# Cross-attention kernel: the opening stage by weight rows, and the batch loop written out

## What was changed

The opening stage goes row by row: as soon as a row of `w_k_ip` is split, PE runs the matmuls of all five key chunks with it, each chunk in a PSUM bank of its own; then the same with `w_v_ip` and four value parts. The image tokens are loaded in four parts between the rows, and constants are issued from ACT. The reordering by heads is done on the host. Splits of the first batch's `x` and context go from POOL to ACT and DVE, two rests of `w_v` rows go from DVE to POOL, the image values are copied by ACT, and masks and key rows are made later, in batch 0. The rows of `w_v` are split in the opening stage and not in batch 0. The loop over batches is written out for every engine; the loop of the output projection stays.

```diff
-        for b in range(apart):
-            period(b, b % turns, b > 0, True)
-        with engine.Fori(0, (B - 1 - apart) // turns) as i:
-            for n in range(apart, apart + turns):
-                period(turns * i + n, n % turns, True, True)
-        period(B - 1, (B - 1) % turns, True, True)
-        period(B, B % turns, True, False)
+        for b in range(B + 1):
+            period(b, b % turns, b > 0, b < B)
...
+    SETUP_WORK = [step for n in range(len(C_PARTS)) for step in [("p", n)] + rows(2 * n, 2 * n + 2)]
+    SETUP_WORK += rows(ROWS_K_IP, ROWS_V_IP + 2) + [("i", n) for n in range(CHUNKS)] + rows(ROWS_V_IP + 2, ROWS_Q)
+    SETUP_WORK += [("x", n) for n in range(len(X_PARTS))] + [("c", n) for n in range(len(C_PARTS))]
+    SETUP_WORK += rows(ROWS_Q, ROWS_K) + [("i", CHUNKS + n) for n in range(2 * QB)] + rows(ROWS_K, ROWS_V)
...
+            return room[:, at:at + D]
...
-            return by_head(whole, True) if n < ROWS_K_IP or ROWS_V_IP <= n < ROWS_K else whole
+            return (hi, lo)[part][:, r, :]
...
-                sp.dma_start(ctx_in[:, 0, :, :], ip_cols).then_inc(ctx_loaded, 16)
-                sp.dma_start(ident_sb[:, :], ident).then_inc(const_in, 16)
-                sp.dma_start(grid_sb[:, :, :], grid).then_inc(const_in, 16)
...
                 for n, (w, _, _, r) in enumerate(W_ROWS):
+                    if n < CB and n % 2 == 0:
+                        sp.dma_start(ctx_in[:, 0, n:n + 2, :], ip_cols[:, n:n + 2, :]).then_inc(ip_in[n // 2], 16)
...
-                    if n == ROWS_V_IP - 1:
+                    if n == ROWS_Q - 1:
                         sp.dma_start(x_in[:, 0, :, :], x_cols[0]).then_inc(x_loaded, 16)
                         sp.dma_start(ctx_in[:, 1, :, :], ctx_cols[0]).then_inc(ctx_loaded, 16)
...
-                        if s == 0 and cur and not last(b):
+                        if first(b) and s == 2:
+                            sp.wait_ge(w_split, ROWS_DVE)
+                            sp.wait_ge(w_split_late, len(ROWS_POOL))
+                            sp.dma_start(probsT[ROWS:P, 0, :, :], key_rows).then_inc(key_rows_loaded, 16)
+                        if s == (2 if first(b) else 0) and cur and not last(b):
...
-                        for n in range(ROWS_K, len(W_ROWS)) if first(b) and s == 1 else ():
-                            row_lo(n)
...
+                for r in range(CB):
+                    if r % 2 == 0:
+                        pe.wait_ge(c_lo_done, r // 2 + 1)
+                    pe.wait_ge(w_split, r + 1)
+                    for c in range(CHUNKS):
+                        for s_part, m_part in PAIRS:
+                            mm = nc.tensor.matmul(ip_acc[c][:, 0:B * IP], (wk_hi, wk_lo)[s_part][:, r, c * P:(c + 1) * P],
+                                                  (cT_hi, cT_lo)[m_part][:, 0, r, 0:B * IP],
+                                                  start=(r == 0 and s_part + m_part == 0),
+                                                  stop=(r == CB - 1 and s_part == 1))
...
+                for r in range(CB):
+                    pe.wait_ge(w_split, ROWS_K_IP + r + 1)
+                    for n in range(2 * QB):
...
```

More of the change, by code:

```diff
@@ L95, in decoupled_cross_attention, with rows, freed @@
     SETUP = [("k_ip", c) for c in range(CHUNKS)] + [("v", n) for n in range(2 * QB)]
-    SETUP_HI = sum(item[0] != "v" for item in SETUP)
-    KEYS_IP = SETUP.index(("v", 0))
+    SETUP_HI = CHUNKS
     RING = 3
-    assert len(SETUP) % RING == 0
     ROWS_K_IP, ROWS_V_IP, ROWS_Q = CB, 2 * CB, 2 * CB + DB
     ROWS_K, ROWS_V = ROWS_Q + CB, ROWS_Q + 2 * CB
[L104 to L109, removed]
+    ROWS_POOL = (ROWS_K + 1, ROWS_K + 4)
+    ROWS_DVE = ROWS_V - len(ROWS_POOL)
+    def rows(at, end):
+        return [("r", n) for n in range(at, end)]
+    SETUP_WORK = [step for n in range(len(C_PARTS)) for step in [("p", n)] + rows(2 * n, 2 * n + 2)]
+    SETUP_WORK += rows(ROWS_K_IP, ROWS_V_IP + 2) + [("i", n) for n in range(CHUNKS)] + rows(ROWS_V_IP + 2, ROWS_Q)
+    SETUP_WORK += [("x", n) for n in range(len(X_PARTS))] + [("c", n) for n in range(len(C_PARTS))]
+    SETUP_WORK += rows(ROWS_Q, ROWS_K) + [("i", CHUNKS + n) for n in range(2 * QB)] + rows(ROWS_K, ROWS_V)
+    assert (CB, DB, len(C_PARTS)) == (8, 5, 4)
     def item_number(b, item):
         return len(SETUP) + ITEMS * b + ORDER.index(item)
+    def freed(b, item):
+        return CHUNKS + ITEMS * b + ORDER.index(item) + 1
     def bank(turn, item):
@@ L151, in sweep @@
     def sweep(engine, period, apart, turns):
-        assert (B - 1 - apart) % turns == 0
-        for b in range(apart):
-            period(b, b % turns, b > 0, True)
-        with engine.Fori(0, (B - 1 - apart) // turns) as i:
-            for n in range(apart, apart + turns):
-                period(turns * i + n, n % turns, True, True)
-        period(B - 1, (B - 1) % turns, True, True)
-        period(B, B % turns, True, False)
+        for b in range(B + 1):
+            period(b, b % turns, b > 0, b < B)
     DRAINED = 4
@@ L222, in decoupled_cross_attention @@
         with nc.sbuf_tensor("spare", [P, SPARE], F32) as spare:
-            STAGES = SPARE // D
+            STACK = SPARE // STACKS
+            STACK_ROWS = (SPARE - STACK) // D
+            STAGES = STACK_ROWS + QB * HC * S // D
         stacked = sb("stacked", [P, STACKS, HC, 2, S], F32R)
@@ L280, in decoupled_cross_attention @@
         shiftsT = scoresT[0:DH, 0, :]
+        ip_acc = [pv, acc[:, 0, :], acc[:, 1, :], acc[:, 2, :], scores[:, 0, :]] + [
+            t.rearrange("p h k -> p (h k)") for t in (scores[:, 2:4, :], scoresT[:, 0:2, :], scoresT[:, 2:4, :])] + [pv]
         OUT_BANKS = [g % RING for g in range(8)]
@@ L296, in stage @@
         def stage(n):
-            whole = spare[:, (n % STAGES) * D:(n % STAGES + 1) * D]
-            return by_head(whole, False) if n < ROWS_K_IP or ROWS_V_IP <= n < ROWS_K else whole
+            room, at = (spare, STACK + n % STAGES * D) if n % STAGES < STACK_ROWS else (
+                probsT.rearrange("p t h q -> p (t h q)"), (n % STAGES - STACK_ROWS) * D)
+            return room[:, at:at + D]
         def split_row(n, part):
             _, hi, lo, r = W_ROWS[n]
-            whole = (hi, lo)[part][:, r, :]
-            return by_head(whole, True) if n < ROWS_K_IP or ROWS_V_IP <= n < ROWS_K else whole
[L307 to L310, removed]
+            return (hi, lo)[part][:, r, :]
         const_in, bias_in, box_in = sem("const_in"), sem("bias_in"), sem("box_in")
@@ L314, in decoupled_cross_attention @@
         w_hi, w_split = sem("w_hi"), sem("w_split")
+        ip_in = [sem(f"ip_in{i}") for i in range(len(C_PARTS))]
+        ip_rows, ip_out, w_split_late = sem("ip_rows"), sem("ip_out"), sem("w_split_late")
         mask_step = sem("mask_step")
@@ L355, in _ @@
             def _(sp):
-                sp.dma_start(ctx_in[:, 0, :, :], ip_cols).then_inc(ctx_loaded, 16)
-                sp.dma_start(ident_sb[:, :], ident).then_inc(const_in, 16)
-                sp.dma_start(grid_sb[:, :, :], grid).then_inc(const_in, 16)
-                sp.dma_start(box[:, :, :, :].rearrange("p b m k -> p (b m k)"), boxes.rearrange(
-                    "b m k -> (b m k)").unsqueeze(0).to_broadcast([P, B * BOXES * 4])).then_inc(box_in, 16)
                 for n, (w, _, _, r) in enumerate(W_ROWS):
+                    if n < CB and n % 2 == 0:
+                        sp.dma_start(ctx_in[:, 0, n:n + 2, :], ip_cols[:, n:n + 2, :]).then_inc(ip_in[n // 2], 16)
                     if n >= STAGES:
                         sp.wait_ge(w_split, n - STAGES + 1)
-                    sp.dma_start(spare[:, (n % STAGES) * D:(n % STAGES + 1) * D], w[r * P:(r + 1) * P, :]) \
-                        .then_inc(stage_in[n % STAGES], 16)
-                    if n == ROWS_V_IP - 1:
+                    sp.dma_start(stage(n), w[r * P:(r + 1) * P, :]).then_inc(stage_in[n % STAGES], 16)
+                    if n == ROWS_Q - 1:
                         sp.dma_start(x_in[:, 0, :, :], x_cols[0]).then_inc(x_loaded, 16)
                         sp.dma_start(ctx_in[:, 1, :, :], ctx_cols[0]).then_inc(ctx_loaded, 16)
-                sp.dma_start(probsT[ROWS:P, 0, :, :], key_rows).then_inc(key_rows_loaded, 16)
-                sp.wait_ge(acc_free, len(SETUP))
+                sp.wait_ge(ip_out, 2 * QB)
                 sp.dma_start(in_blocks(v_ip_dram), v[:, :, :]).then_inc(v_ip_saved, 16)
@@ L494, in _ @@
                 nc.gpsimd.memset(shifts[:, :, :].bitcast(F32), 0.0).then_inc(shifts_cleared, 1)
[L495 to L504, removed]
-                pool.wait_ge(shifts_cleared, 1)
[L506 to L511, removed]
+                for n in ROWS_POOL:
+                    pool.wait_ge(w_hi, n + 1)
+                    nc.gpsimd.tensor_tensor(split_row(n, 1), stage(n), split_row(n, 0).bitcast(F32), ALU.subtract) \
+                        .then_inc(w_split_late, 1)
+                pool.wait_ge(shifts_cleared, 1)
```

(127 more changed lines are left out.)

## The computation

```python
q = split_heads(x @ w_q); k = split_heads(text @ w_k); v = split_heads(text @ w_v)
k_ip = split_heads(ip @ w_k_ip); v_ip = split_heads(ip @ w_v_ip)
out = sdpa(q, k, v) + sdpa(q, k_ip, v_ip, mask=mask_ip)
out = merge_heads(out) @ w_out + b_out + x
```

## The kernel as it stood

| what | value |
|---|---|
| time, median of 3 runs | 2082.6 us (2081.3 to 2082.76) |
| the profiled execution's own time | 2084.51 us |
| its span | 2082.7 us |
| PE busy | 2040.6 us (98%), 16888 matmuls |
| DVE / ACT / POOL busy | 1182.9 / 1233.0 / 694.4 us |
| granted PE clock, mean | 0.996 |
| instructions | 51860 |

### Profiler output for the unedited kernel

The page is one execution under the profiler, slowest core; times in us unless marked ns, Lnnn a source line. Parts: engine busy times, 40 slices in busy tenths (PEclk is TensorE's granted clock), DMA queues, the critical chain, the costliest instruction groups (busy, mean ns, idle before and its releaser), DMA issues.

```text
span 2082.7 us, 51860 instructions
## 1 busy us (share of the span) xinstructions
PE 2040.6 (98%) x16888; PEld 1899.3 (91%) x16888; DVE 1182.9 (57%) x2624; ACT 1233.0 (59%) x4079; POOL 694.4 (33%) x1462
## 2 busy tenths in 40 slices
PE   6899999999999999999999999999999999999999
PEld 6799999989999989999989999989999999899999
DVE  7655655555665555565556665556555556633333
ACT  6366666666666666666666666666666666511110
POOL 4333333333333333333333333333333333323332
PEclk9999999999999999999999999999999999999999
DMA  8577777767777767777767777777777777666665
GB/s 272 121 117 123 123 123 120 120 115 122 123 123 122 120 115 120 123 123 120 119 101 115 113 118 120 120 120 120 120 119 120 120 119 134 174 218 222 220 223 192
DMA packets 165224, 284.75 MB, mean 137 GB/s; under 512 B 13984, under 2 KB 117792, under 8 KB 160704
## 3 DMA queue, kind: packets, MB, share of 16 engines
q1 hardware_dynamic: 164928, 281.21, 70.2%
HBM read 112.72 MB, written 42.60 MB: 75 GB/s over the span
## 4 chain that ended last, share of the span: by engine, by line
PE 92%; DVE 3%; issue 1%; DMA 1%; ACT 1%; SPq 0%; POOL 0%; DVEq 0%; ACTq 0%; POOLq 0%
PE acc L879 69%; PE pv L944 7%; PE scores L975 7%; PE scoresT L990 7%; PE scoresT L960 2%; DVE wk_lo L724 1%; ACT scores L634 1%; DMA x_in<-in_x_dram 1%; DVE neg_max L797 1%; DVE wv_lo L724 0%; DMA stacked<-qk 0%; DMA spare<-in_L_xattn_w_k_ip_dram 0%; DVE wq_lo L724 0%; POOL x_in L555 0%; DVE mask L710 0%
## 5 line engine op out<-in xcount | busy, mean ns | idle before, releaser
L634 ACT ACTIVATE scores<-scores,neg_max 128x248 f32<-128x248 f32 x1280 | 562.2, 439 | 338.8 <-DVE neg_max L797 338.1
L677 ACT ACTIVATE probsT<-scoresT 128x1024 f32<-128x1024 f32 x320 | 331.1, 1035 | 193.8 <-PE scoresT L990 193.6
L530 POOL TENSOR_TENSOR shift<-neg_max,logs 128x8 f32<-128x8 f32 x320 | 64.5, 202 | 1116.1 <-ACT logs L647 1005.6
L879 PE MATMUL acc<-cT_hi,wk_hi 128*128 128x248 f32 (+1 forms) x1320 | 373.4, 283 | 16.1 <-DVE wk_lo L724 14.3
L797 DVE TENSOR_REDUCE neg_max<-scores 128x4 f32<-128x992 f32 x320 | 377.4, 1179 | 0.0
L879 PE MATMUL acc<-cT_hi,wk_lo 128*128 128x248 f32 (+2 forms) x1344 | 374.8, 279 | 0.0
L879 PE MATMUL acc<-cT_lo,wk_hi 128*128 128x248 f32 (+1 forms) x1320 | 367.5, 278 | 0.0
L879 PE MATMUL acc<-wv_hi,cT_hi 128*128 128x320 f32 x1056 | 334.8, 317 | 2.1 <-DVE v L744 1.9
L879 PE MATMUL acc<-wv_hi,cT_lo 128*128 128x320 f32 x1056 | 326.9, 310 | 0.0
L879 PE MATMUL acc<-wv_lo,cT_hi 128*128 128x320 f32 x1056 | 326.9, 310 | 0.0
L879 PEld LDWEIGHTS acc<-cT_hi,wk_hi 128*128 128x128 f32 x1320 | 251.3, 190 | 31.2 <-issue 25.4
(11 more groups left out here) (77 smaller groups left out, 4105.1 us busy)
## 6 DMA issues: line engine op xcount, KB each, us to landing
stacked<-qk SPq DMA_DIRECT2D x480, 256.0 KB, 6.3
ctx_in<-in_ctx_cols_dram SPq DMA_DIRECT2D x32, 1024.0 KB, 6.0
x_in<-in_x_cols_dram SPq DMA_DIRECT2D x32, 640.0 KB, 8.6
attn_dram<-attnT SPq DMA_DIRECT2D x160, 128.0 KB, 4.3
late<-attn_dram SPq DMA_DIRECT2D x30, 640.0 KB, 7.2
late<-in_x_dram SPq DMA_DIRECT2D x30, 640.0 KB, 5.1
out_dram<-x_in SPq DMA_DIRECT2D x16, 640.0 KB, 6.2
out_dram<-ctx_in SPq DMA_DIRECT2D x15, 640.0 KB, 6.0
```

The costliest lines, as they stand in the source:

```text
L530: nc.gpsimd.tensor_tensor(shift[:, r, :, :], neg_max[:, r, :, :], logs[:, r, :, :], ALU.subtract).then_inc(shift_step, 1)
L634: ins = nc.scalar.activation(scores[:, h, 0:TEXT], scores[:, h, 0:TEXT], ACT.Exp, bias=neg_max[:, r, 0, h:h + 1], accum_out=sums[:, r, 0, ...
L677: nc.scalar.activation(probsT[:, t, :, :], scoresT[:, :, :], ACT.Exp).then_inc(probsT_done, 1)
L879: mm = nc.tensor.matmul(to, stationary(s_part, n), moving(m_part, n), start=(n == 0 and s_part == 0 and m_part == 0), stop=(n == blocks - ...
```

## Measured

The kernel now needs 1.7% less time.

The kernel after takes 2049.11 us (median of 4 runs, 2048.82 to 2049.71) against 2082.68 us (4 runs, 2081.3 to 2086.05): ratio 0.9834, 95% interval 0.9818 to 0.9849, 33.6 us less. The forecast was 2054 us, range 2044 to 2065. The profiled execution of after took 2048.86 us, its span is 2047.0 us, and its mean granted clock 1.000 (0.996 before).

What follows compares the result with a forecast made beforehand. The prediction took TensorE to bound the kernel, almost never idle from the first scores on. From 2082.6 us it took 7.5 for the branches and 21 for the opening, giving about 2054 us, range 2044 to 2065.

Steps and rivals of the forecast that it cites:

- the second term: At the loop's four backward branches: TensorE's four waits for issue, 7.5 us in all, go, so minus 7.5 us.
- The two terms: Branches minus 7.5 us and opening minus 21 us, added together, with later steps repeating unchanged.
- The opening: Before batch 0: first scores at 57 to 62 us instead of 80.17, so minus 18 to 23 us, taken as 21.
- the transfers set the pace: In the opening: 14.8 MB of weight rows and tokens take about 49 us at 302 GB/s, 43 at full share.
- TensorE ends the image matmuls near 40 us: In the opening: TensorE keeps up, its 216 matmuls at 147 ns ending near 40 us.
- contiguous splits and row order: In the opening: splits at 0.76 us a row and weights in row order, with which the transfers set the pace.
- The way to slower: Written-out stream waits for instructions once in each of 30 batches, 1.9 us each: 57 us, about 2118 us; slower 0.02.

## Looking back

### Why the prediction was right about the time, and where its steps were not

The main cause of the measured 33.6 us is the shorter opening. Set matmul against matmul, the two traces moved apart by 22.9 us in the first 100 us and by another 13.2 us at the four backward branches of the loop. The forecast of 2054 us had 21 and 7.5 us. It lies 5 us above the 2049.11 us measured, and the larger part of the miss is the second term.

**The branches: the term was mis-sized.** The prediction took only TensorE's own waits at the four branches, 7.5 us. With the loop alone written out the kernel took 2071.56 us instead of 2085.05: 13.5 us. Each branch also stopped VectorE for 3.0 to 3.1 us, at the first one in the path to the next scores, and behind two of the four TensorE's granted clock stood at its lower level, 1.2 instead of 2.4 GHz, for 3.4 us. The Trainium skill's page "Runtime: NRT & Kernel Launch", section "Instruction fetch mechanics", says that instructions are prefetched in sequence and that a taken branch to a place outside the loaded window stalls until it is fetched. The traces agree: TensorE's waits for issue of 1.5 to 2.3 us occur at the four branches and are gone from the written-out kernel.

**The two terms were added as if they were apart.** They are not. The new opening with the old loop took 2072.58 us, only 12.5 below the kernel before, so writing out the loop is worth 23.5 us there and 13.5 us with the old opening. In the profiled execution of that kernel (2078.39 us) the opening is still 23.5 us shorter than in the kernel before; the branches take 17.4 us of it back. In the new opening's kernel with the loop, TensorE waited 11.3 us more for the stacking transfers, and its clock stood at the lower level for 20.5 us around the branches. The stacking was issued close behind the next batch's token loads: 1.1 to 1.2 us at the three branches where TensorE waited for it (3.6 to 4.0 us), 2.4 us at the fourth, where it did not. The old opening's kernel issued it 2.6 to 4.0 us behind them and did not wait for it at its branches. With the loads issued behind the stacking the wait was gone (3.6 us over the whole kernel instead of 14.8), but that edit cost 84 us by itself, so what the queueing costs in time isn't settled, nor why the new opening brings the two issues closer.

**The opening: size right, its parts only half named.** The prediction let the transfers set the pace. They ran at 383 GB/s from 20 to 40 us, a DMA share of 1.02, and were over at about 45 us (330 GB/s from 40 to 45, 49 from 45 to 50), near the fast end of the forecast. TensorE was as full, busy 29.2 of the 30 us from 10 to 40; which of the two set the pace wasn't tried. The prediction's guess that TensorE ends the image matmuls near 40 us held (38.8). Behind that, VectorE's last splits, which overwrite the image values' weights, and 8.6 us from the issue of the stacking to the first scores set the end; the first scores came at 56.6 us, where 57 to 62 was forecast, and 80.2 before. Part of the old opening's length was the clock: behind a wait of 4.1 us at the handover to the first batch it stood at 1.2 GHz for 6.8 us, and in the new opening it does not fall. What the prediction gave to contiguous splits and row order was in fact shared by three parts, each put back alone in the new kernel:

- strided splits: plus 6.2 us. They were named, and the price of a row (1.36 instead of 0.82 us) was near the 1.25 and 0.76 us that the prediction's rows give. Made alone in the old kernel, the same change gave 10.8 us;
- matmuls by chunks instead of rows: plus 5.5 us. The row order was in the sum only through the transfers' pace;
- the splits of the first batch's x and context on POOL: plus 8.2 us, the largest, and not in the prediction at all. TensorE then stands still for 9.1 us until POOL has its last rest of the context, and VectorE's splits beside it slow from 0.82 to 1.38 us.

The three make 19.9 of 22.9 us if they add. The strided splits, 10.8 us in one kernel and 6.2 in the other, show that the parts need not add; the rest (an earlier first matmul, where masks and copies are made) wasn't tried alone. POOL also slows VectorE: with contiguous splits alone, one split took 0.83 us, and 1.47 us while POOL worked. The Trainium skill's page "SBUF — State Buffer", section "Who interferes with whom", says that a VectorE instruction with two SBUF inputs contends with a GpSimd instruction that reads SBUF. The trace agrees, by those two durations.

**The way to slower did not come.** The fear was a stop for instructions in each of 30 batches. TensorE shows no wait for issue after the change. The 2118 us given for that case was also mis-added: it leaves out the 7.5 us that the forecast takes off for the branches, and with them it is 2111 us.

### What to carry to other kernels

Price a backward branch by all engines and by what follows it, not by the wait that the bounding engine shows: here 7.5 us of waits were 13.5 us of time, and 23.5 us in a kernel whose stacking transfers went out close behind other loads after the branch. In an opening stage, list for each engine what must be finished before the first batch can start; here seven splits on POOL (seven casts and seven subtractions), whose subtraction of a 128 x 512 part took 1.7 us where VectorE's took 0.69, cost 8.2 us, more than the strides (6.2) or the order of the matmuls (5.5) that the eye falls on first.

### What the runs showed that was not expected

- One split on VectorE, 128 x 640 fp32, took 0.83 us contiguous, 1.36 strided by heads, 1.47 contiguous beside POOL, and 1.99 with both.
- Two rests of `w_v` rows that the change gave to POOL slowed two of VectorE's own rows beside them in the kernel after, to 1.68 and 2.20 us: 2.2 us more, for two rows of 0.83 us saved. Whether the kernel is faster without this move wasn't run. The rows (the 3.80 us are the two slow ones):

```profile
40.73 1.58 POOL L498 TENSOR_TENSOR wv_lo<-spare,wv_hi 128x640 fp32r<-128x640 f32 x1 [39.84 <-ACT wv_hi L580]
41.31 3.80 DVE L733 TENSOR_TENSOR wv_lo<-spare,wv_hi 128x640 fp32r<-128x640 f32 x2 [0.42 <-ACT wv_hi L580]
42.82 1.60 POOL L498 TENSOR_TENSOR wv_lo<-probsT,wv_hi 128x640 fp32r<-128x640 f32 x1 [0.52 <-ACT wv_hi L580]
```

- Written out, the kernel after spread over 0.9 us (4 runs); with the loop put back, over 12.6 us (4 runs).
- The transfers reached 383 GB/s from 20 to 40 us, at a DMA share of 1.02; the old opening had 302 at 0.87.
